# Gated cross-attention block on one core: q kept in rows and stacked by a transposing DMA, scores in pairs of heads, output product two tiles behind

### What is the reference?

```python
x = x + tanh(g_xattn) * xattn(layernorm(x), ctx, mask, Wq, Wk, Wv, Wo)
x = x + tanh(g_ffn)   * ffn(layernorm(x), w_gate, w_up, w_down)

# xattn: x (2, 2048, 512), ctx (2, 77, 512), 16 heads of 32
q = shape(H @ Wq) * 32 ** -0.5
k, v = shape(T @ Wk), shape(T @ Wv)
attn = softmax(einsum('bhqd,bhkd->bhqk', q, k) + (1 - mask) * finfo.min)
out = einsum('bhqk,bhkd->bhqd', attn, v) @ Wo

# ffn: every operand quantised to FP4 in blocks of 16 with a scale, inner width 1408
gate, up = fp4_linear(x, w_gate), fp4_linear(x, w_up)
out = fp4_linear(silu(gate) * up, w_down)
```

### What does the change do?

q is projected in row layout: the x halves are the stationary operand, Wq moves, and the product is 12 matmuls of 512 columns. ScalarE and VectorE write the high and the low half of each head side by side (32 + 32 columns), so that two heads fill 128 columns; one transposing DMA of 128 x 1024 turns them into eight stationary operands with rows high, low, high, low. The keys are laid out once, by twelve DMAs, in two versions: high keys under both the high and the low rows, and low keys under the high rows, with zeros for the other head of the pair. A pair of heads then takes two matmuls of 154 columns. Both halves of x are turned by one DMA of 128 x 1024 instead of two of 128 x 512. The output transposes, product, gate and residual move one tile later, the order of the lists of all engines changes, there is a fourth PSUM bank in the ring, and the small scaling of the weight scales moves from VectorE to GpSimd. The feed-forward part is not touched.

```diff
+def over_tiles(eng, emit, emit_last=None, tail=1, head=1):
...
-        Kh, Kl = (sb(n, [P, BATCH, GROUPS, GK], F16) for n in ("Kh", "Kl"))
+        keys = sb("keys", [P, 2, 2, 2, GROUPS * BATCH * KEYS], F16)
+        q_row = sb("q_row", [P, HEADS * PAIR], F16)
+        q_parts = q_row[:].rearrange("p (h s d) -> p h s d", s=2, d=DH)
+        queries = sb("queries", [P, HEADS // 2, P], F16)
...
-        xTh, xTl = sb("xTh", [P, KC * P], F16), sb("xTl", [P, KC * P], F16)
-        (x_h, w_h), (x_l, w_l) = ((K[n][:, 0, :], K[n][:, 1, :]) for n in ("zTh", "zTl"))
-        qTh, qTl = sb("qTh", [P, 2, GROUPS * P], F16), sb("qTl", [P, 2, GROUPS * P], F16)
+        xT = sb("xT", [P, 2, KC * P], F16)
+        xTh, xTl = xT[:, 0, :], xT[:, 1, :]
+        (x_h, x_l), (w_h, w_l) = ((K[n][:, 0, :], K[n][:, 1, :]) for n in ("zTh", "zTl"))
+        x_share, x_eps = sb("x_share", [P, 1]), sb("x_eps", [P, 1])
...
+        kTh, kTl = (F[:, 16 * D:16 * D + GROUPS * BATCH * KEYS] for F in (Fh, Fl))
...
+        def bank_keys(bank):
+            return slice(bank * 2 * BATCH * KEYS, (bank + 1) * 2 * BATCH * KEYS)
+
+        def stack_keys(eng, place, heads):
+            half, product, part = ((kTh, 0, 0), (kTl, 1, 0), (kTh, 0, 1))[place]
+            for i in heads:
+                rows = slice((2 * (i % 2) + part) * DH, (2 * (i % 2) + part + 1) * DH)
+                eng.dma_start(keys[rows, product, i // 2, i % 2, :], half[i * DH:(i + 1) * DH, :]).then_inc(keys_stacked, 16)
...
-            def turn_weight(u):
+            def turn_weight_high(u):
                 sp.wait_ge(wT_hi, u + 1)
                 sp.dma_start_transpose(by_chunk(Fh[:, u * D:(u + 1) * D]), w_h).then_inc(w_turned, 16)
+
+            def turn_weight_low(u):
                 sp.wait_ge(wT_lo, u + 1)
                 sp.dma_start_transpose(by_chunk(Fl[:, u * D:(u + 1) * D]), w_l).then_inc(w_turned, 16)
             def turn_x(t):
                 sp.wait_ge(q_ps, t)
-                sp.wait_ge(xT_hi, t + 1)
-                sp.dma_start_transpose(by_chunk(xTh[:]), x_h).then_inc(x_turned, 16)
                 sp.wait_ge(xT_lo, t + 1)
-                sp.dma_start_transpose(by_chunk(xTl[:]), x_l).then_inc(x_turned, 16)
-
+                sp.dma_start_transpose(by_chunk(xT[:].rearrange("p s n -> p (s n)")), K["zTh"][:].rearrange("p s n -> p (s n)")).then_inc(x_turned, 16)
+
+            def turn_q(t):
+                sp.wait_ge(q_lo, t + 1)
+                wait_past(sp, scores, 2 * t)
+                sp.dma_start_transpose(queries[:], q_row[:]).then_inc(q_turned, 16)
+
+            sp.wait_ge(zeroed, 1)
+            sp.wait_ge(keys_hi, 2)
+            stack_keys(sp, 0, (0, 1, 2, 3))
+            stack_keys(sp, 2, (0, 1))
+            sp.wait_ge(keys_lo, 2)
+            stack_keys(sp, 1, (0, 1))
+            turn_q(0)
             load(2)
-            for t in range(TILES):
+            turn_q(1)
+            turn_x(2)
+            load(3)
+            turn_weight_high(0)
+            turn_weight_low(0)
+            for t in range(1, TILES):
                 if t + 3 < TILES:
                     load(t + 3)
-                if t == 0:
-                    turn_x(2)
-                turn_weight(t)
-                if 0 < t < TILES - 2:
+                turn_weight_high(t)
+                if t + 2 < TILES:
                     turn_x(t + 2)
-                if t == TILES - 3:
+                if t + 1 < TILES:
+                    turn_q(t + 1)
+                if t == TILES - 2:
                     sp.wait_ge(w_x_done, TILES)
                     load_unit(LAST_UNIT, 1)
+                turn_weight_low(t)
...
+                nc.gpsimd.tensor_scalar(w_out[:, a, :], w_scale[:], X_SCALE if is_tile(u, Z_JOB) else W_SCALE, None,
+                                        ALU.mult).then_inc(w_out_done, 1)
...
                 weight_divide(t + 1, 1 - a)
+                if past(t, 3):
+                    residual(t - 3)
                 pool.wait_ge(w_abs_done, t + 2)
-                if past(t, 2):
-                    residual(t - 2)
+                if norm:
+                    row_mean(t + 3, 1 - a)
                 weight_round(t + 1, 1 - a, t + 3 if norm else None)
-                if norm:
-                    row_rstd(t + 3, 1 - a)
-
-            over_tiles(pool, step, tail=2)
+
+            over_tiles(pool, step, head=2, tail=2)
+            residual(TILES - 3)
...
             def keys_high(bank):
-                act.wait_ge(zeroed, 2)
                 act.wait_ge(keys_ps, bank + 1)
-                for g in (2 * bank, 2 * bank + 1):
-                    for i in range(4):
-                        rows = slice(DH * i, DH * i + DH)
-                        ps = key_block(key_banks[bank][rows], g).rearrange("p (b k) -> p b k", k=KEYS)
-                        nc.scalar.activation(Kh[rows, :, g, i * KEYS:(i + 1) * KEYS], ps, ACT.Copy,
-                                             scale=K_SCALE / (C_SCALE * W_SCALE)).then_inc(keys_hi, 1)
+                nc.scalar.activation(kTh[:, bank_keys(bank)], key_banks[bank][:, 0:2 * BATCH * KEYS], ACT.Copy,
+                                     scale=K_SCALE / (C_SCALE * W_SCALE)).then_inc(keys_hi, 1)
...
-                nc.scalar.activation(qTh[:, a, :], ring[r][:], ACT.Copy, scale=Q_FACTOR).then_inc(q_hi, 1)
+                if not is_tile(t, 0):
+                    act.wait_ge(q_turned, 16 * t)
+                nc.scalar.activation(q_parts[:, :, 0, :], by_head(ring[r]),
+                                     ACT.Copy, scale=Q_FACTOR).then_inc(q_hi, 1)
...
                     norm = not isinstance(t, int) or t + 3 <= TILES
-                    weight_high(t)
                     if not isinstance(t, int) or t + 2 <= TILES:
                         row_apply(t + 2, a)
                     if ahead(t, 2):
                         x_row_high(t + 2, a)
-                    weight_abs(t + 1)
-                    exp(t, 0)
                     if norm:
                         row_sum(t + 3, 1 - a, j + 1 + a)
+                    weight_high(t)
+                    exp(t, 0)
+                    if past(t, 2):
+                        o_high(t - 2, slot(1 - a, OT_JOB))
+                    weight_abs(t + 1)
                     q_high(t + 1, 1 - a, slot(a, Q_JOB))
-                    o_high(t - 1, slot(a, OT_JOB))
                     p_high(t, 0)
                     if norm:
                         row_square(t + 3, 1 - a)
                     exp(t, 1)
-                    gate(t - 1, slot(a, WO_JOB))
                     p_high(t, 1)
+                    if past(t, 2):
+                        gate(t - 2, slot(a, WO_JOB))
...
-                nc.vector.scalar_tensor_tensor(out=x_l, in0=xn[:, a, :], scalar=X_SCALE, in1=x_h,
-                                               op0=ALU.mult, op1=ALU.subtract).then_inc(xT_lo, 1)
+                nc.vector.tensor_tensor(x_l, xn[:, a, :], x_h, ALU.subtract).then_inc(xT_lo, 1)
...
-                nc.vector.scalar_tensor_tensor(out=qTl[:, a, :], in0=ring[r][:], scalar=Q_FACTOR, in1=qTh[:, a, :],
+                nc.vector.scalar_tensor_tensor(out=q_parts[:, :, 1, :], in0=by_head(ring[r]), scalar=Q_FACTOR, in1=q_parts[:, :, 0, :],
...
+                if is_tile(t, 0):
+                    first_step(t, a, j)
+                    return
+                p_low(t - 1, 1)
                 softmax_max(t, 0)
                 softmax_shift(t, 0)
-                if not first:
-                    weight_low(t)
-                    sum_inverse(t - 1)
-                    normalise(t - 1)
-                    if ahead(t, 2):
-                        x_row_low(t + 2, a)
+                sum_inverse(t - 1)
+                normalise(t - 1)
+                if ahead(t, 2):
+                    x_row_low(t + 2, a)
+                if past(t, 2):
+                    o_low(t - 2, slot(1 - a, OT_JOB))
+                softmax_max(t, 1)
                 q_low(t + 1, 1 - a, slot(a, Q_JOB))
-                if not first:
-                    o_low(t - 1, slot(a, OT_JOB))
-                else:
-                    values_cut(0)
-                    values_cut(1)
-                    values_low(0)
-                    values_low(1)
-                    values_cut(2)
-                    values_low(2)
-                    values_cut(3)
-                    values_low(3)
-                softmax_max(t, 1)
-                if first:
-                    x_row_low(2, 0)
                 softmax_shift(t, 1)
                 p_low(t, 0)
-                if first:
+                weight_low(t)
+                weight_amax(t + 2, a, j + 1)
+                weight_scale(t + 2)
+                weight_inverse(t + 2, a)
...
-            def project_q(r, groups):
-                for g in groups:
-                    n = 0
-                    for c in range(KC):
-                        for w, x in ((Wqh, xTh), (Wqh, xTl), (Wql, xTh)):
```

(212 more changed lines are left out.)

102 lines of the change are left out of this document (49 added, 53 removed).

### Where does the old version spend its time?

How to read it: one execution, slowest core, us unless ns; L and a number is a source line. 1 busy time by engine, 2 the same in 40 slices (tenths; PEclk the granted TensorE clock), 3 DMA queues, 4 the chain that set the end, 5 groups by cost and what they waited for, 6 DMA issues and landing times.

```text
span 1089.7 us, 21399 instructions
## 1 busy us (share of the span) xinstructions
PE 1034.8 (95%) x7384; PEld 603.3 (55%) x7384; DVE 905.2 (83%) x1591; ACT 531.0 (49%) x961; POOL 470.8 (43%) x625
## 2 busy tenths in 40 slices
PE   3789999999999787999999999999999999999998
PEld 3677777777777543444444444444444444444444
DVE  6888988988989758787888788788878887887867
ACT  5678787787787443343333334333433333343221
POOL 4478878878778522222233233223222232332120
PEclk9999999999999998999999999999999999999999
DMA  6263443553433102223223222322232232223214
GB/s 220 58 108 88 116 105 88 111 104 96 109 88 82 30 10 46 47 55 66 63 46 70 57 56 46 72 65 46 57 66 60 46 72 58 52 46 72 65 37 83
DMA packets 211667, 77.97 MB, mean 72 GB/s; under 512 B 195739, under 2 KB 198043, under 8 KB 211637
## 3 DMA queue, kind: packets, MB, share of 16 engines
q1 hardware_dynamic: 210917, 77.49, 32.1%
q10 hardware_dynamic: 720, 0.09, 0.1%
HBM read 21.71 MB, written 8.39 MB: 28 GB/s over the span
## 4 chain that ended last, share of the span: by engine, by line
PE 60%; DVE 1%; ACT 1%; POOL 1%; issue 0%; DMA 0%; SPq 0%; ACTq 0%; DVEq 0%; POOLq 0%
PE down_ps L1611 20%; PE gate_ps L1588 20%; PE up_ps L1588 20%; PE late_ps L1628 1%; DMA hTl<-h_l 0%; DVE h_neg L1427 0%; ACT squares L1273 0%; ACT z L1279 0%; DVE z_x L1383 0%; DVE h_x L1421 0%; POOL f_rstd L1220 0%; ACT h_h L1308 0%; ACT row L1269 0%; DVE z_amax L1369 0%; SPq L1174 0%
## 5 line engine op out<-in xcount | busy, mean ns | idle before, releaser
L1233 POOL TENSOR_TENSOR h_q<-h_neg,h_nscale 128x768 f32<-128x768 f32 (+1 forms) x62 | 99.8, 1609 | 323.3 <-DVE h_neg L1427 323.3
L1588 PE MATMUL gate_ps<-Fh,zTh 128*128 128x512 f16 (+1 forms) x384 | 139.3, 363 | 3.4 <-ACT silu L1296 2.3
L1588 PE MATMUL up_ps<-Fh,zTh 128*128 128x512 f16 (+1 forms) x384 | 139.4, 363 | 2.1 <-DVE h L1404 2.1
L1296 ACT ACTIVATE silu<-gate_ps 128x512 f32<-128x512 f32 (+1 forms) x96 | 53.5, 557 | 178.4 <-PE gate_ps L1588 178.2
L1588 PE MATMUL gate_ps<-Fh,zTl 128*128 128x512 f16 (+1 forms) x384 | 139.4, 363 | 0.0
L1588 PE MATMUL gate_ps<-Fl,zTh 128*128 128x512 f16 (+1 forms) x384 | 139.4, 363 | 0.0
L1588 PE MATMUL up_ps<-Fl,zTh 128*128 128x512 f16 (+1 forms) x384 | 139.4, 363 | 0.0
L1588 PE MATMUL up_ps<-Fh,zTl 128*128 128x512 f16 (+1 forms) x384 | 139.3, 363 | 0.0
L1404 DVE SCALAR_TENSOR_TENSOR h<-up_ps,silu 128x512 f32<-128x512 f32 (+1 forms) x96 | 62.1, 646 | 87.3 <-PE up_ps L1588 86.4
L1611 PE MATMUL down_ps<-Fh,hTh 128*128 128x512 f16 x341 | 130.0, 381 | 4.1 <-DMA hTl<-h_l 4.1
L1611 PE MATMUL down_ps<-Fl,hTh 128*128 128x512 f16 x341 | 130.0, 381 | 0.0
(11 more groups left out here) (223 smaller groups left out, 2702.1 us busy)
## 6 DMA issues: line engine op xcount, KB each, us to landing
w_raw<-in_units SPq DMA_DIRECT2D x33, 256.0 KB, 2.6
X<-in_x SPq DMA_DIRECT2D x32, 256.0 KB, 3.1
out_x<-X SPq DMA_DIRECT2D x32, 256.0 KB, 2.3
X<-in_Wk SPq DMA_DIRECT2D x2, 512.0 KB, 8.0
X<-in_Wq SPq DMA_DIRECT2D x2, 512.0 KB, 9.5
X<-in_Wv SPq DMA_DIRECT2D x1, 1024.0 KB, 10.5
X<-in_Wo SPq DMA_DIRECT2D x1, 1024.0 KB, 11.1
hTh<-h_h SPq DMA_TRANSPOSE x34, 3.7
```

Of the source, the lines that this page charges most:

```text
L1233: nc.gpsimd.tensor_tensor(blocks(h_q[:, halves[i]]), blocks(h_neg[:, halves[i]]), block_scalars(h_nscale[:, half_blocks[i]], half_blocks[i ...
L1296: nc.scalar.activation(silu[:, i, 0:width(c)], gate_ps[i][:, 0:width(c)], ACT.Silu, scale=1 / (X_SCALE * W_SCALE)).then_inc(S["silu"], 1)
L1588: last = nc.tensor.matmul(dst[:, 0:width(c)].rearrange("p (u n) -> p u n", n=P), x[:, a, at], w[:, units + first:units + first + count, k, :],
```

### What were the times without the change?

| what | value |
|---|---|
| median of 3 runs | 1091.09 us (1090.37 to 1092.07) |
| the profiled execution's own time | 1091.52 us |
| its span in the profile | 1089.7 us |
| PE busy (TensorE matmul) | 1034.8 us, 95% |
| PEld busy (TensorE weight load) | 603.3 us, 55% |
| DVE busy (VectorE) | 905.2 us, 83% |
| ACT busy (ScalarE) | 531.0 us, 49% |
| POOL busy (GpSimd) | 470.8 us, 43% |
| DMA, share of 16 engines by queue q1 | 32.1% |

### What did the forecast say?

It took TensorE to bound the attention: 9.85 us a tile, 0.45 us less, saves 14 us over 31 tiles; the end costs about 1 us, start and feed-forward about nothing. Forecast 1078 us, range 1067 to 1091 us.

### Did it help?

Run time went down by 1.1%.

The kernel after the change takes 1079.16 us (1076.13 to 1080.49), against 1091.38 us for the kernel before in the same comparison: a ratio of 0.9885, 95% interval 0.9862 to 0.9908, 12.2 us faster.

What follows compares the result with a forecast made beforehand.

Steps and rivals of the forecast that it cites:

- first step: In the attention, TensorE was taken to bound the old kernel: busy 94.25 of 97 us at the full clock.
- taking 0.6 us of them from each tile: TensorE in the attention: 0.1 us less in q projection, 0.5 us in scores; 31 tiles would give 19 us.
- The count of columns itself: TensorE per tile: q projection from 2.67 to 2.58 us, score matmuls from 1.56 to 1.04 us.
- waits for VectorE that were small: Output product two tiles behind: takes its waits for VectorE away, which were called small; no size given.
- 9.85 us a tile: Attention's tile time after the change, 0.45 us less than before.
- where I had 14: Saving in the attention over 31 tiles: 14 us, from 0.45 us less a tile.
- the loop through q and its DMA: Attention: next scores can start after 9.1 to 9.9 us, just about the 9.7 us TensorE needs.
- my 6 us: By the order of the lists, q is complete on VectorE about 6 us after a step begins.
- VectorE's 8.9 us of work a tile: VectorE in the attention: some 8.9 us of work in 9.7 us, so little slack.
- the start and the end: Start: key stacking and first q's turning about offset the dropped key copies; end: one more output product, about 1 us.
- where I had it unchanged: Feed-forward part: claimed to stay as it was.

### Why was the prediction right in the time and wrong in its first step?

The forecast was 1078 us; 1079.16 us was measured, against 1091.38 us before.

**Wrong: that TensorE's columns bound the kernel before, and that taking 0.6 us of them from each tile is what saves time.** The windows view had TensorE busy 94.25 of 97 us, and I took that for the limit. With 0.52 us of score matmuls left out of the old kernel, as much as the new pairing saves on the scores, it took 1091.66 us against 1091.9 us: nothing. With 0.86 us left out of the output product instead, it took 1080.1 us, 11.7 us less. The count of columns itself was about right: TensorE's busy time fell from 10.07 to 9.41 us a tile. But what set the period of 10.36 us was a loop through the output product, and only work on it counts. The old kernel's timelines show its length:

```profile
199.95 0.82 DVE L770 TENSOR_TENSOR PTl<-prob_ps,PTh 128x640 f16<-128x640 f32 x1 [0.82 <-ACT PTh L524]
...
205.34 0.69 DVE L787 TENSOR_TENSOR oTl<-ring,oTh 128x512 f16<-128x512 f32 x1
206.18 0.38 PE L1009 MATMUL ring<-Woh,oTh 128*128 128x512 f16 x1 [0.17 <-DVE oTl L787]
...
208.55 0.38 PE L1009 MATMUL ring<-Woh,oTl 128*128 128x512 f16 x1
208.96 0.69 ACT L514 ACTIVATE gated<-ring,gates 128x512 f32<-128x512 f32 x1 [0.65 <-PE ring L1009]
209.55 0.69 ACT L524 ACTIVATE PTh<-prob_ps 128x640 f16<-128x640 f32 x1
210.28 0.82 DVE L770 TENSOR_TENSOR PTl<-prob_ps,PTh 128x640 f16<-128x640 f32 x1 [0.66 <-ACT PTh L524]
```

VectorE starts the low half of the probabilities at 199.95 us and goes on without a real gap to the low half of o, which ends at 206.03; the output product starts at 206.18 and runs to about 208.9; ScalarE's gate and copy follow; VectorE takes up the next low half at 210.28. That is 6.1 + 4.2 = 10.3 us. The Trainium skill, Perfetto Trace Analysis, section Identifying the Most-Contended Engine, warns that matmul busy time is no good measure of how close a kernel is to its roofline. This case agrees as far as it goes: TensorE was busy 97% of the stretch, and half a microsecond of matmuls a tile could go without any change of the time.

**The main cause of the 12.2 us: the change opens the loop through the output product, and once it is open the fewer score columns count.** A tile took 10.36 us and takes 9.99. Three moves take links out of that loop: the output product works on the tile before last, ScalarE's gate stands behind its copy of the probabilities, and VectorE's low half of the weight block, 0.68 us, has moved out of the steps that lead to the low half of o. Between 150 and 340 us VectorE waited 13.3 us for ScalarE's copy of the probabilities before; after, no such wait shows. Once the loop is open, columns count: with 0.52 us of score matmuls added to the new kernel it took 1085.3 us, 6.2 us more, while leaving out as much in the old kernel gave nothing. So about half of the 12.2 us hangs on the scores' columns, and the parts don't add up one by one.

**Open: how much of it is the output product two tiles behind.** I had said that it takes away waits for VectorE that were small. By itself, in the old kernel, it gave 2.9 us (1088.9 us; 10.33 us a tile). There the next loop is nearly as long: VectorE's ten steps from the first maximum to the second shift (202.90 to 209.65 us, the low half of the weight block among them), then the exponential, the transposes, the values and the next scores, to the next first maximum at 213.22. Put back to one tile behind in the new kernel, together with q's low half ahead of the second maximum, the kernel took 1108.05 us, 10.88 us a tile. But what VectorE stands idle for in that run is ScalarE's high half of q, 0.98 us a tile, and not the copy behind the product. The product's own loop there I estimate from its timelines at 9.6 us: 4.8 us of VectorE's steps to the low half of o, without that wait, and 4.9 us from there to the end of ScalarE's copy. That is less than the 9.99 us of the new kernel, so the product one tile behind may do as well once the gate and the weight block's low half have moved. No run has that kernel, and how the gain is shared between the product's place, VectorE's list, ScalarE's list and the queue was not separated.

**Right in size, by luck: 9.85 us a tile.** It was measured at 9.99, from 10.36 us and not 10.3, so the steady part gave 11.0 us where I had 14. The figure came from TensorE's columns, which didn't set the period before, and VectorE's longer scale step, below, which I hadn't counted, is on the cycle that sets it after: with a shorter one a tile took 9.69 us.

**Right: the loop through q and its DMA just fits.** I had the DMA of 1,024 columns landing after 3 to 3.7 us, and the next scores after 9.1 to 9.9 us (my 6 us and the DMA add up to 9.0 to 9.7). It lands after 3.0. With q about 1.5 us later, by a second DMA ahead of its own, a tile took 10.66 us and the kernel 1100.5 us: 0.67 us a tile came through, so there are about 0.8 us of slack in the loop.

**Wrong in size: VectorE's 8.9 us of work a tile.** It is 92.64 of 97 us, or 9.5 us of a tile's 9.99. The line of the step that makes scales of 32 block maxima, first of the old kernel and then of the new one (shortest, median and longest duration in ns):

```profile
L732 DVE TENSOR_SCALAR w_scale<-w_amax x33: 170/182/633, 26.1 to 367.6; 128x32 f32<-128x32 f32 x33
```

```profile
L779 DVE TENSOR_SCALAR w_scale<-w_amax x33: 182/681/683, 23.7 to 351.7; 128x32 f32<-128x32 f32 x33
```

In the new order it runs into a GpSimd product in nearly every tile, and it ends when the product ends. The timelines of VectorE and GpSimd in the kernel after, with VectorE's steps from the second maximum of a tile to the first of the next, and the TensorE matmuls that they release:

```profile
208.03 0.80 DVE L802 TENSOR_REDUCE neg_max<-score_ps 128x8 f32<-128x616 f32 x1 [0.34 <-PE score_ps L1033]
...
211.38 0.68 DVE L773 TENSOR_REDUCE w_amax<-w_raw 128x32 f32<-128x512 f32 x1
211.47 1.27 POOL L421 TENSOR_TENSOR w_x<-w_x,w_abs 128x512 f32<-128x512 f32 x1
212.10 0.68 DVE L779 TENSOR_SCALAR w_scale<-w_amax 128x32 f32<-128x32 f32 x1
212.81 0.35 DVE L784 RECIPROCAL w_inv<-w_scale 128x32 f32<-128x32 f32 x1
213.09 0.76 DVE L813 TENSOR_TENSOR PTl<-prob_ps,PTh 128x640 f16<-128x640 f32 x1
213.90 0.22 PE L1051 MATMUL out_ps<-Vh,PTh 128*128 128x99 f16 x1 [0.47 <-DVE PTl L813]
...
217.92 0.80 DVE L802 TENSOR_REDUCE neg_max<-score_ps 128x8 f32<-128x616 f32 x1
```

This is the cycle that sets the new kernel's period: 5.9 us of VectorE from 208.03 to the start of the values at 213.90, then 4.0 us of values, q projection and second scores on TensorE to 217.92, 9.89 us in this tile. The scale step is on it, its 0.68 us ends at 212.78, and GpSimd's product had ended at 212.74. The Trainium skill, SBUF — State Buffer, section Who interferes with whom, has it that a VectorE tensor_scalar that can use both port pairs shares one with GpSimd, that the later of the two waits for the whole of the other's instruction, and that a tensor_reduce never does. The trace agrees: done as a reduce the step took 187 ns, and the kernel 1069.4 us, 9.8 us less than the change.

**Wrong in size: the start and the end.** I had the start at nothing and the end at 1 us more. At the start the small key copies gave back more than I had counted: each of the two groups of eight small VectorE copies was 2.62 us and is now one copy of 0.47 us, and those of ScalarE went from 2.49 to 0.42 us. That this is what pays for the stacking DMAs and leaves 2.5 us I argue from the two traces; no run tests it. At the end one more output product lies behind the last tile, and 2.0 us are lost. The feed-forward part took 0.6 us more, where I had it unchanged. These and the steady part's 3 us too much nearly cancel.

### What carries over to other kernels?

An engine that is busy 97% of a steady stretch need not set its period: follow one loop through the lists of all engines, add its links, and see whether the sum is the period, before any saving on an engine is counted. To open such a loop pays only as much as the next longest loop allows: working a tile further behind gave 2.9 us by itself here. A step whose input comes late must not stand ahead of work that is ready in an engine's list: q's low half ahead of the second maximum left VectorE idle for 0.98 us a tile. When steps change places, look at what runs on GpSimd at the new time of each small VectorE step.

### What did the runs show of the hardware that I had not expected?

A VectorE tensor_scalar of 32 elements a row took 681 ns beside a GpSimd product, and 182 ns in the old order, where it met at most the last 0.1 us of one; as a reduce of the same shape it took 187 ns beside the same product. One transposing DMA of 128 x 1024 is issued in 1.23 us and lands after 3.0 to 3.1 us, while two of 128 x 512 took 1.2 us each to issue and 2.4 to 2.5 us each to land: the larger one took little more of the queue than one of the smaller.
